# First edge stage of a four-layer graph kernel: inverse roots moved from GpSimd to ScalarE and VectorE, radial layer two and the scatter one group later

## The edit

The power on GpSimd becomes, for each of the two norms, an Identity and a Sqrt on ScalarE (`deviation`), and one group step later a reciprocal and three more small operations on VectorE (`one_over`), which are one Newton step. The second radial layer, the radial output, the store of its result, the final scaling, the slot store and the scatter run at a lag one larger than before, and the order of the stage functions on each engine is new.

```diff
@@ SyncE
-                at(1, radial_store)
+                at(2, radial_store)
                 at(1, S_store)
-                at(2, x1_slots_store)
-            pipeline(sp, s0_step, EDGE_GROUPS, 2, -1)
+                at(3, x1_slots_store)
+            pipeline(sp, s0_step, EDGE_GROUPS, 3, -1)
@@ GpSimd
                 at(0, gather_dst(x0_table, s0["xb"], s0d["xd_in"], range(1)))
-                at(2, rsqrt(1, s0, 2, 1.0, LN_EPS))
                 at(0, gather_dst(x0_table, s0["xb"], s0d["xd_in"], range(1, G)))
-                at(2, scatter(0, x1_table, bW, s0["x"]))
-                at(1, rsqrt(0, s0, 1, 1.0 / D, LN_EPS))
+                at(3, scatter(0, x1_table, bW, s0["x"]))
@@ ScalarE
+            def deviation(n, s, m, mult):
+                def stage(g, u, use):
+                    act.wait_ge(*s[f"mv{m}"](g + 1))
+                    reuse(act, s[f"rs{m}"], g)
+                    act.activation(vv[n][u][:, 1, :], mv[n][u][:, :, 1], ACT.Identity, bias=neg_eps_4[:, 0:1], scale=-4.0 * mult)
+                    act.activation(vv[n][u][:, 0, :], mv[n][u][:, :, 1], ACT.Sqrt, bias=eps_4[:, 0:1],
+                                   scale=4.0 * mult).then_inc(s[f"var{m}"].sem, 1)
+                return stage
             def s0_step(at):
                 at(0, radial_square)
                 at(0, radial_exp)
+                at(1, radial_hidden(1, mb1h, mb1))
+                at(3, x_of(1, s0, 2, 0, wide, bA2, s0d["x_st"]))
                 at(0, radial_hidden(0, mb0h, mb0))
-                at(2, x_of(1, s0, 2, 0, wide, bA2, s0d["x_st"]))
+                at(1, radial_copy)
                 at(1, square_of(1, square2, s0["h_mm"], s0["sq2"], s0["mv1"]))
-                at(0, radial_hidden(1, mb1h, mb1))
-                at(0, radial_copy)
+                at(2, deviation(1, s0, 2, 1.0))
+                at(1, deviation(0, s0, 1, 1.0 / D))
@@ TensorE
             def s0_step(at):
+                at(1, radial_h1)
                 at(1, sum_runs(0, bA, [0], segd[0]["src_in"], None))
                 at(0, radial_h0)
                 at(1, s0_h)
-                at(0, radial_h1)
-                at(0, radial_out)
+                at(1, radial_out)
@@ VectorE
+            def one_over(n, s, m):
+                def stage(g, u, use):
+                    count = s[f"nw{m}"]
+                    half_r, t, v4 = rstd[n][u][:, 1, :], newton[n][u][:, :], vv[n][u][:, 1, :]
+                    dve.wait_ge(*s[f"var{m}"](g + 1))
+                    dve.reciprocal(half_r, vv[n][u][:, 0, :]).then_inc(count.sem, 1)
+                    dve.wait_ge(*count(3 * g + 1))
+                    dve.tensor_tensor(t, half_r, v4, ALU.mult).then_inc(count.sem, 1)
+                    dve.wait_ge(*count(3 * g + 2))
+                    dve.tensor_tensor(t, t, half_r, ALU.mult).then_inc(count.sem, 1)
+                    dve.wait_ge(*count(3 * g + 3))
+                    dve.scalar_tensor_tensor(rstd[n][u][:, 0, :], t, 3.0, half_r, ALU.add, ALU.mult).then_inc(s[f"rs{m}"].sem, 1)
+                return stage
             def s0_step(at):
+                at(3, rows_to_write(0))
+                at(2, one_over(0, s0, 1))
+                at(3, one_over(1, s0, 2))
+                at(3, shift(1, s0, 2))
                 at(1, columns_of(0))
                 at(1, select)
                 at(0, radial_clip)
                 at(2, residual(s0, 1))
                 at(2, statistics(1, bA2, s0, 2, s0["y"]))
+                at(1, radial_hidden(1, hid1, "w_mm"))
+                at(2, aggregate(1, s0, 2))
                 at(0, radial_emb)
-                at(2, aggregate(1, s0, 2))
                 at(1, carry(0, [0], s0["h_mm"]))
                 at(1, s0_xb)
-                at(1, select_mean)
-                at(2, rows_to_write(0))
-                at(2, shift(1, s0, 2))
                 at(0, radial_hidden(0, hid0, "h1_mm"))
                 at(1, sum_of_squares(0, square2, s0, 1, s0["sq2"]))
                 at(1, s0_fg)
-                at(0, radial_hidden(1, hid1, "w_mm"))
+                at(1, select_mean)
```

More of the change, by code:

```diff
@@ L57 @@
 BN = 6
-SCALED = 31
+SCALED = 33
 SUMS = (G, 2 * G, G, G)
@@ L146, in build @@
         half_beta2 = sb("half_beta2", [P, D])
+        eps_4, neg_eps_4 = (sb(n, [P, 1]) for n in ("eps_4", "neg_eps_4"))
         center = sb("center", [P, P])
@@ L242, in build @@
         ratio = pair("ratio", [P, G])
+        newton = [pair(f"newton{n}_", [P, G]) for n in range(2)]
         root = pair("root", [P, G])
@@ L391, in build @@
                                   + (" dst_in*16 S_st*32" if k == 0 else " S_in=dst_in*16"), E) for k in range(4)]
-        s0 = signals("cinv h_mm sq2 fg mv1 var1 rs1 xb y st2 mv2 var2 rs2 shift x", E)
+        s0 = signals("nw1=ni*3 nw2=a2*3 cinv h_mm sq2 fg mv1 var1 rs1 xb y st2 mv2 var2 rs2 shift x", E)
         s0d = signals_by_buffer(f"xd_in*{16 * G} x_st*16", E)
@@ L751, in s0_step @@
                 at(0, gather_dst(x0_table, s0["xb"], s0d["xd_in"], range(1)))
-                at(2, rsqrt(1, s0, 2, 1.0, LN_EPS))
                 at(0, gather_dst(x0_table, s0["xb"], s0d["xd_in"], range(1, G)))
-                at(2, scatter(0, x1_table, bW, s0["x"]))
-                at(1, rsqrt(0, s0, 1, 1.0 / D, LN_EPS))
-            pipeline(pool, s0_step, EDGE_GROUPS, 2)
+                at(3, scatter(0, x1_table, bW, s0["x"]))
+            pipeline(pool, s0_step, EDGE_GROUPS, 3)
             slots_done(pool, 0)
@@ L917, in s0_step @@
                 at(0, radial_exp)
+                at(1, radial_hidden(1, mb1h, mb1))
+                at(3, x_of(1, s0, 2, 0, wide, bA2, s0d["x_st"]))
                 at(0, radial_hidden(0, mb0h, mb0))
-                at(2, x_of(1, s0, 2, 0, wide, bA2, s0d["x_st"]))
+                at(1, radial_copy)
                 at(1, square_of(1, square2, s0["h_mm"], s0["sq2"], s0["mv1"]))
-                at(0, radial_hidden(1, mb1h, mb1))
-                at(0, radial_copy)
-            pipeline(act, s0_step, EDGE_GROUPS, 2)
+                at(2, deviation(1, s0, 2, 1.0))
+                at(1, deviation(0, s0, 1, 1.0 / D))
+            pipeline(act, s0_step, EDGE_GROUPS, 3)
             slots_done(act, 0)
@@ L1309, in _ @@
             scaled(dve.memset(ones_part[:, :], 1.0))
+            scaled(dve.memset(eps_4[:, :], 4.0 * LN_EPS))
+            scaled(dve.memset(neg_eps_4[:, :], -4.0 * LN_EPS))
             scaled(dve.memset(ones3[:, :], 1.0))
@@ L1709, in s0_step @@
                 at(1, s0_fg)
-                at(0, radial_hidden(1, hid1, "w_mm"))
-            pipeline(dve, s0_step, EDGE_GROUPS, 2)
+                at(1, select_mean)
+            pipeline(dve, s0_step, EDGE_GROUPS, 3)
             slots_done(dve, 0)
```

## The computation

```python
# layer 0: x = layernorm(x + L0(x)); 25,000 edges, sorted by dst
agg_h = segment_sum(feature[src], dst, num_segments=n_nodes)
h = einsum('nd,od->no', agg_h, W) + b
mu = mean(h); var = mean(square(h - mu))
h = (h - mu) * rsqrt(var + 1e-5) * gamma + beta
x = (x + h - mean(x + h)) / sqrt(var(x + h) + 1e-5)

# the radial network of layer 1, per edge
emb = exp(-0.5 * ((clip(r, 0, 1) - centers) / sigma) ** 2) * NB ** 0.5 * (r <= 1)
h = silu(emb @ mlp_w0 + mlp_b0)
h = silu(h @ mlp_w1 + mlp_b1)
w = h @ mlp_w2 + mlp_b2
```

## Baseline

| | before |
|---|---|
| time, median of 3 | 3826.56 us (3818.36 to 3828.09) |
| profiled execution: its own time, its span | 3819.2 us, 3817.4 us |
| GpSimd busy | 2806.5 us (74%) |
| TensorE matmuls busy | 2717.5 us (71%) |
| VectorE busy | 2475.7 us (65%) |
| ScalarE busy | 1688.1 us (44%) |
| first edge stage: starts of its first and last gather of source rows | 1058.8 us, 1930.7 us |

### Profiler output for the unedited kernel

How to read it: one execution, slowest core, us unless ns; L and a number is a source line. 1 busy time by engine, 2 the same in 40 slices (tenths; PEclk the granted TensorE clock), 3 DMA queues, 4 the chain that set the end, 5 groups by cost and what they waited for, 6 DMA issues and landing times. The chain is left out here.

```text
span 3817.4 us, 64636 instructions
## 1 busy us (share of the span) xinstructions
PE 2717.5 (71%) x12966; PEld 1843.8 (48%) x12966; DVE 2475.7 (65%) x9414; ACT 1688.1 (44%) x3631; POOL 2806.5 (74%) x3346
## 2 busy tenths in 40 slices
PE   0699999999866666666646656666674787888876
PEld 0466666666633333333325655545553554555443
DVE  5699999999855555555547667646663555555554
ACT  0588888888733333333312222234443334433433
POOL 3688888888777777777755555468885777777775
PEclk9999999999955555555558889889997888888888
DMA  3444443444333444444435555445552222222221
GB/s 101 104 144 145 140 138 138 144 144 141 116 108 114 118 118 124 118 120 122 125 97 146 143 136 150 130 135 152 149 156 71 61 71 66 68 74 69 69 71 42
DMA packets 390947, 436.72 MB, mean 114 GB/s; under 512 B 112259, under 2 KB 242982, under 8 KB 390898
## 3 DMA queue, kind: packets, MB, share of 16 engines
q1 hardware_dynamic: 339570, 339.86, 29.2%
q0 software_dynamic: 50176, 95.81, 9.2%
q10 hardware_dynamic: 1152, 0.52, 0.1%
HBM read 236.45 MB, written 207.38 MB: 116 GB/s over the span
## 5 line engine op out<-in xcount | busy, mean ns | idle before, releaser
L673 POOL TENSOR_TENSOR rstd<-vv,neg_half 128x4 f32<-128x4 f32 x637 | 663.2, 1041 | 53.2
L714 POOL DMA_INDIRECT bA<-x_table,idx x392 | 380.1, 970 | 133.8 <-issue 107.3
L1632 DVE SCALAR_TENSOR_TENSOR sums<-mask,sums,ps 128x128 f32<-128x128 bf16 x980 | 307.6, 343 | 213.3 <-PE ps L1120 197.5
L714 POOL DMA_INDIRECT bW<-x_table,idx x196 | 194.6, 993 | 223.3 <-issue 184.9
L845 ACT ACTIVATE bF<-bA,shifts,rstd 128x128 f32<-128x128 f32 x392 | 161.4, 482 | 422.8 <-DVE shifts L1690 422.6
L1512 DVE SCALAR_TENSOR_TENSOR bA<-ps,rstd,bD 128x128 f32<-128x128 f32 x392 | 110.4, 344 | 313.6 <-POOL rstd L673 313.6
L671 POOL TENSOR_SCALAR vv<-mv 128x4 f32<-128x4 f32 x637 | 126.0, 198 | 177.8 <-DVE mv L1487 83.7
L1487 DVE TENSOR_REDUCE mv<-square 128x4 f32<-128x512 f32 x294 | 197.4, 671 | 91.4 <-ACT square L854 91.4
L1129 PE MATMUL ps<-emb_row,m 8*64 8x512 f32 x98 | 96.1, 1082 | 217.4 <-DVE emb_row L1657 217.4
L743 POOL DMA_INDIRECT out<-bF,scat x196 | 195.9, 999 | 70.2 <-issue 57.4
L714 POOL DMA_INDIRECT bA<-in_x,idx x196 | 193.8, 989 | 70.3 <-issue 64.5
(11 more groups left out here) (264 smaller groups left out, 8194.6 us busy)
## 6 DMA issues: line engine op xcount, KB each, us to landing
x_table<-bF SPq DMA_DIRECT2D x196, 256.0 KB, 2.0
x_table<-bW SPq DMA_DIRECT2D x98, 264.0 KB, 2.4
bA<-in_x SPq DMA_DIRECT2D x98, 256.0 KB, 3.0
x_table<-bD SPq DMA_DIRECT2D x98, 256.0 KB, 2.7
out<-bO SPq DMA_DIRECT2D x98, 256.0 KB, 2.2
mask<-goes_on_line SPq DMA_DIRECT2D x196, 128.0 KB
bS<-same_run SPq DMA_DIRECT2D x98, 256.0 KB
dst_row<-in_dst_line SPq DMA_DIRECT2D x49, 256.0 KB
```

Source lines behind the costliest of these rows:

```text
L673: pool.tensor_tensor(rstd[n][u][:, 0, :], vv[n][u][:, 0, :], neg_half[:, 0:G], ALU.pow).then_inc(s[f"rs{m}"].sem, 1)
L714: pool.indirect_dma_start(out=buf[u][:, j, :], out_offset=None, in_=table_, in_offset=bass.IndirectOffsetOnAxis(ap=idx[u][:, col + j:col + ...
L1632: dve.scalar_tensor_tensor(sums[h][u][:, j, :], mask[u][:, j, :], before, ps[u][b][:, j, :], ALU.mult, ALU.add).then_inc(s["sums"].sem, 1)
```

## Forecast, written ahead of the run

GpSimd was taken to bound the first edge stage at 18.1 us a group; a new 20.7 us ring adds 2.6 us times 49, 127 us, plus a few of drain: 3955 us expected, between 3885 and 4010.

## On the chip

Slower: a run takes 2.5% more time than it did.

The changed kernel takes 3919.86 us (median of 4, 3917.67 to 3922.68) against 3827.32 us for the kernel before: the ratio is 1.0252, with a 95% interval of 1.0232 to 1.0271. It is 92.5 us slower.

What follows compares the result with a forecast made beforehand.

Steps and rivals of the forecast that it cites:

- the ring: First edge stage: a once-per-group chain through VectorE, TensorE and ScalarE, about 20.7 us against 18.1 us before.
- the table load between square and exponential: ScalarE, first edge stage: a 1.28 us load in the chain before hidden layer two, making VectorE wait about 2 us.
- the bound: First edge stage: GpSimd fills 18.1 us a group; without roots its floor falls to 15.4 us, up to 130 us less.
- 9.5 us of VectorE: VectorE's work per group from sum of squares to emb_row: 10.5 us less some 2.8, plus eight operations of about 0.2.
- 7.9 of TensorE: TensorE's work per group after emb_row: radial_h0 1.97 us, s0_h 3.8 us and radial_out 2.08 us.
- 1.2 of ScalarE: ScalarE's work per group after radial_out: radial copy 0.59 us, then the square about 0.57 us.
- about 2 of waiting: VectorE waits about 2 us per group for hidden layer two, as ScalarE's chain with the table load outlasts residual and statistics.
- The way to the other side: TensorE granted full clock: its 7.9 us halve to about 4, the ring takes 16.8 us, kernel near 3765 us.
- the price of a step: First edge stage: each group step 2.6 us longer than 18.1 us, times 49 is 127 us.
- The "few" us for one more step of drain: End of the first edge stage: a few us added for one more step of drain.

## Review

### Why the prediction was right

The change takes the inverse roots of the first edge stage off GpSimd, puts them on ScalarE and VectorE, and gives every engine a new order. The prediction said slower, 3955 us between 3885 and 4010; the kernel took 3919.86 us against 3827.32 us, ratio 1.0252 (1.0232 to 1.0271).

The main cause: the new orders and the root work together close a ring through VectorE, TensorE and ScalarE that goes round once for each group, 20.3 us long on average, where GpSimd had set 18.2 us. Neither does it alone: with the new orders and the roots back on GpSimd the kernel took 3825.60 us, as before. The largest part of the ring that is owed to order alone is that ScalarE copies the radial output before it squares the layer's output, so that the square waits for a matmul it has no use for. With the square and the roots put ahead of that copy, and nothing else changed, the kernel took 3794.01 us, 126 us less than the changed kernel and 0.9908 (0.988 to 0.9935) of the kernel before. Its second part is the table load between square and exponential: with the loads gone, by a function that needs none in place of the root (the kernel then leaves the root out), it took 3855.61 us, 64 us less. With both, 3736.90 us. The third part is the small operations that make up the roots: without them as well as the loads, which is the kernel with the roots back on GpSimd, it took 30 us less than without the loads alone.

Point by point:

- The prediction held that GpSimd was the bound and would be relieved. Right: its busy share in mid-stage fell from 79% to 56%, the floor of its twelve indirect DMAs is about 15.3 us a group by starts, and it now waits 5.5 us a step for ScalarE.
- It named the ring and its members. Right: from one sum of squares to the next the trace adds up to the step with nothing left over. Predicted were 9.5 us of VectorE, 7.9 of TensorE, 1.2 of ScalarE and about 2 of waiting, 20.7 us; measured in one step of mid-stage 9.3, 7.8, 1.1 and 2.0 us, 20.3 us.
- It held that the alternation of root and exponential costs table loads, and put one of them, between square and exponential, in the ring. Right: each group has two loads of 1.28 us; both taken out saved 64.3 us, which is 1.3 us a group, and VectorE's wait for hidden layer two fell from 2.03 to 0.83 us. The other load stands ahead of the root, whose results are written by 1508.40 in a step where VectorE asks for them at 1508.68, 0.28 us to spare. The Trainium skill, page "ScalarE: Activation LUTs", section "Table sets: the hidden batching unit", says that exponential and root are in different sets and that alternating them loads twice; the trace agrees, with 98 loads in the stage for 49 groups. The same page of the Trainium skill, section "What ACT_TABLE_LOAD costs", adds about 1380 ns of drain to 1283 ns of load for each switch. Here the square ends at 1512.82, the load runs from 1512.91 to 1514.19 and the exponential starts at 1514.21, so a switch took about 1.4 us between neighbours and not 2.7, and the measurement decides.
- The way to the other side that the prediction named, TensorE at its full clock in the ring, did not open: the granted clock of the stage stayed at 0.50, the 1.2 GHz level, before and after and in all four experiments.
- The size. The mis-sized term is the price of a step, 2.6 us times 49, 127 us. By the sums of squares the step grew by 2.15 us (18.16 to 20.31), 103 us over 48 steps, less 2.5 us at the ends of the stage. Most of the gap is in the prediction's own working. Its VectorE terms, 10.5 us less 2.8 and plus eight times 0.2, make 9.3 us, as measured, and not 9.5; and 18.5 us with a wait of about 2 make 20.5 and not 20.7. Added up as they stand, its terms give 20.3 us, the measured mean. That they meet the mean so closely is partly luck, since the steps are not equal: those of mid-stage alternate between 20.3 and 20.6 us, and the first few are shorter (19.86 us between the sums of squares at 1118.19 and 1138.05 us). In these, 0.36 us pass from the shift to the selection on VectorE and 0.71 us in the step from 1506.28, which is most of the difference; why they do was not tried. The "few" us for one more step of drain came to 1.5 us in the kernel with the same lags and the roots on GpSimd; the 11.6 us of the changed kernel are the longer step again.

Left open: how much of the ring the eight small VectorE operations are worth by themselves. The trace has 1.48 us from the first reciprocal to the shift, all on the ring, 71 us over 48 steps. The 30 us above is a lower bound for them and ScalarE's four small operations together, since GpSimd's pace hides the rest; no run took the VectorE operations out alone.

### What to carry to other kernels

When work is taken off the fullest engine, look for the chain that goes round once per step through the others, in program order on each engine: its length can be the next floor where every busy share is low, as it was here with no engine above 59%. In it, an operation that waits for something late must not stand ahead of one that others wait for; moving one copy behind one square was worth 126 us, more than the whole change had cost. A function moved to ScalarE brings table loads if its neighbours use another set; what a load costs depends on where in the ring it falls, and here one of the two was free, by a margin of 0.28 us. To read the pace of such a stage, take an operation on the ring: the gathers here ran ahead and showed 1.86 us of the 2.15 us, with the rest seeming to be drain.

### What the runs showed of the hardware

The ring times of single-engine operations add up by their starts, not by their lengths: ScalarE's 0.58 us copy holds the next operation back 0.48 us, and VectorE's small operations on 128 x 4 elements follow each other every 0.2 us even through a semaphore of their own, for 0.16 us of work. The power on GpSimd took 1.04 us for the same 128 x 4 elements, against about 0.7 us on VectorE for reciprocal and Newton step together; to that come an Identity and a root of about 0.3 us each on ScalarE, and its table loads.
